# A two-layer graph kernel: one clamp per half row block, and its two adjacency slots handed back together

### What does this kernel compute?

```python
# layer 0
h = relu(layernorm(x))
x = x + ((adj == 1).astype(x.dtype) @ h + x)
# layer 1
h = relu(layernorm(x))
wh = h @ weight_w
e = (wh @ a_src)[:, None] + (wh @ a_dst)[None, :]
e = leaky_relu(e, negative_slope=0.01)
scores = where(adj > 0, e, -1e9)
x = x + softmax(scores, axis=1) @ wh + bias
```

### Which lines change?

Both quarters of a half row block are now waited for first, and then one instruction clamps all 4096 columns of it. It raises `clamped` by 2 at its end, where each of the two instructions raised it by 1 at its own end. The waits of `pack` (for both quarters) and of the loads (for quarter m - 4) are as before.

```diff
                     for q in range(2):
                         wait_apart(dve, adj_landed[2 * (r % 2) + q], (turn * NB + (r // 2 + 1)) * 16)
-                        nc.vector.tensor_scalar(
-                            clamped_adj[:, r % 2, q * HALF // 2:(q + 1) * HALF // 2, :].rearrange("p t i -> p (t i)"),
-                            adj_in[:, 2 * (r % 2) + q, :],
-                            0.0, 2.0, ALU.max, ALU.min, saturate=False).then_inc(clamped, 1)
+                    nc.vector.tensor_scalar(
+                        clamped_adj[:, r % 2, :, :].rearrange("p t i -> p (t i)"),
+                        adj_in[:, 2 * (r % 2):2 * (r % 2) + 2, :].rearrange("p s n -> p (s n)"),
+                        0.0, 2.0, ALU.max, ALU.min, saturate=False).then_inc(clamped, 2)
```

### What does the profiler show before the change?

One profiled execution on the slowest core, in us unless ns is written; L12 is line 12 of the kernel. 1 busy time (PEld: TensorE's weight loads), 2 busy tenths in 40 slices (PEclk: granted clock), 3 DMA queues, 4 the chain that ended last, 5 costly groups with the idle time before them and its releaser, 6 DMA issues. The chain is left out here.

```text
span 1428.9 us, 43236 instructions
## 1 busy us (share of the span) xinstructions
PE 1253.7 (88%) x16613; PEld 1208.4 (85%) x16613; DVE 1150.8 (81%) x2248; ACT 862.7 (60%) x1534; POOL 374.7 (26%) x469
## 2 busy tenths in 40 slices
PE   0678788899898989988787998999999999999997
PEld 0677677798788888887777888999999998999997
DVE  7878888988988998898887668888877776576764
ACT  3223221654365446442224988999999889898891
POOL 3224434432544255345434210111100000000000
PEclk9989988999999999999899999999999999999999
DMA  8799999999999999999994011111100000000000
GB/s 247 290 405 405 388 402 390 374 406 366 373 363 399 367 368 379 380 364 392 395 411 156 5 61 52 61 37 37 37 16 17 16 16 2 16 17 17 5 5 10
DMA packets 76450, 301.85 MB, mean 211 GB/s; under 512 B 31152, under 2 KB 37296, under 8 KB 43584
## 3 DMA queue, kind: packets, MB, share of 16 engines
q1 hardware_dynamic: 53152, 285.33, 52.0%
q10 hardware_dynamic: 23200, 15.13, 3.5%
HBM read 287.72 MB, written 12.71 MB: 210 GB/s over the span
## 5 line engine op out<-in xcount | busy, mean ns | idle before, releaser
L369 PE MATMUL psum<-gparts,arena 128*128 128x195 bf16 x7168 | 621.8, 249 | 15.8 <-issue 12.2
L369 PEld LDWEIGHTS psum<-gparts,arena 128*128 128x128 fp8e4 x7168 | 618.9, 98 | 18.4 <-issue 17.1
L318 ACT ACTIVATE arena<-arena,d_col 128x512 int8<-128x512 f32 x896 | 554.3, 709 | 55.2 <-DVE arena L350 52.7
L642 PE MATMUL psum<-arena 128*128 128x192 bf16 x4096 | 399.8, 261 | 30.5 <-DVE arena L460 25.7
L642 PEld LDWEIGHTS psum<-arena 128*128 128x128 fp8e4 x4096 | 367.5, 104 | 39.5 <-issue 32.7
L448 DVE TENSOR_SCALAR arena<-arena 128x2048 fp8e4<-128x2048 int32 x256 | 332.0, 1325 | 47.4 <-DMA arena<-adj 36.5
L628 PEld LDWEIGHTS psum<-pack,arena 128*128 128x128 fp8e4 x4096 | 116.3, 96 | 123.2 <-issue 122.3
L628 PE MATMUL psum<-pack,arena 128*128 128x16 bf16 x4096 | 121.9, 170 | 109.0 <-DVE arena L448 108.4
L326 DVE TENSOR_SCALAR arena<-words 128x512 uint16 (+1 forms) x448 | 105.3, 307 | 113.5 <-PE psum L369 109.0
L773 ACT ACTIVATE arena<-psum 128x512 uint16<-128x512 f32 x128 | 75.9, 593 | 183.5 <-PE psum L628 183.0
L460 DVE TENSOR_SCALAR arena<-arena 128x512 uint16<-128x512 uint16 x512 | 148.5, 350 | 17.3 <-ACT arena L773 17.2
(11 more groups left out here) (110 smaller groups left out, 806.9 us busy)
## 6 DMA issues: line engine op xcount, KB each, us to landing
arena<-adj SPq DMA_DIRECT2D x256, 1024.0 KB, 8.0
partial_sums<-gparts ACTq DMA_DIRECT2D x16, 390.0 KB, 7.3
arena<-partial_sums SPq DMA_DIRECT2D x8, 780.0 KB, 4.5
arena<-s_row SPq DMA_DIRECT2D x16, 256.0 KB, 3.5
gparts<-s_row ACTq DMA_DIRECT2D x9, 256.0 KB, 3.5
arena<-x ACTq DMA_DIRECT2D x16, 128.0 KB, 13.9
x_rows<-arena ACTq DMA_DIRECT2D x16, 128.0 KB, 9.5
wh_rows<-arena ACTq DMA_DIRECT2D x16, 128.0 KB, 17.9
```

The source lines that it names most:

```text
L318: last = nc.scalar.activation(sign[:, h % 2, k, :], s_rows[:, par, :], ACT.Sign, bias=d_col[:, t:t + 1])
L369: last = nc.tensor.matmul(psum[:, 4 * par + b, g * 3 * DE:(g + 1) * 3 * DE], m[:, slot, (h % 2) * HC + k, b * P:(b + 1) * P].bitcast(FP8), ...
L642: last = nc.tensor.matmul(psum[:, bank, 0:3 * D], m8[:, t, :], h_parts[:, tt, :, :].rearrange("p c d -> p (c d)"), start=(tt == 0), stop=( ...
```

### How long did it take before?

| | before |
|---|---|
| time, median of 3 runs | 1431.59 us (1431.3 to 1436.11) |
| profiled execution: time, span | 1430.73 us, 1428.9 us |
| TensorE busy | 1253.7 us (88%) |
| VectorE busy | 1150.8 us (81%) |
| ScalarE busy | 862.7 us (60%) |
| GpSimd busy | 374.7 us (26%) |
| clamp (L448), 256 instructions | 332.0 us busy, mean 1325 ns |
| idle of VectorE just before a clamp | 47.4 us, of it 36.5 us until a load of `adj` had landed |
| load of 1 MB of `adj`, issue to landing, median | 8.0 us |
| HBM traffic | read 287.72 MB, written 12.71 MB |

### Did it help?

Change in run time: +2.5%.

| | before | after |
|---|---|---|
| time, median | 1433.85 us (4 runs, 1431.3 to 1437.36) | 1468.87 us (4 runs, 1466.48 to 1474.01) |
| profiled execution: time, span | 1430.73 us, 1428.9 us | 1474.01 us, 1472.2 us |
| last quarter of `adj` landed at | 766.2 us | 808.6 us |

The changed kernel takes 1.0246 times as long, with a 95% interval of 1.0213 to 1.028: 35 us slower. In the profiled executions the spans differ by 43.3 us, and the last landing of a quarter by 42.4 us. So nearly all of it is lost while the adjacency is read; layer 1 takes what it took, within 1 us. The profiled execution of after is the slowest of its four, 5 us above the median, so the sums from its trace come to some 42 us where the medians differ by 35 us.

What follows compares the result with a forecast made beforehand. It took the DMA transfers to bound the kernel while the adjacency is read, VectorE close behind. Losses of 28 + 8 = 36 us, less some 4 us of the clamps' gain, made 32 us: 1463 us, between 1438 and 1490 us.

Steps and rivals of the forecast that it cites:

- the transfers bound the kernel: While the adjacency is read: DMA engines busy 0.98 to 1.00 at 375 to 392 GB/s set the pace, VectorE following closely.
- the slack of 4.9 us before and 1.1 us after, from 2 us of start-up: How late a clamp may start before the load queue runs dry, with some 2 us from issue to first data.
- 28 us in the turns with early layer 1 products, 8 us in the others, by VectorE's lumps: Transfer time lost when other VectorE work delays clamps: 3.5 us in each of 8 turns, 1 us in 8 others.
- the gain of the wide instruction, under 0.1 us per half: Merged clamp estimated at 2.3 us against 2.36 us for two, in 128 halves: 8 us of VectorE in all.
- The other side: Start-up well under 2 us, VectorE's delays made up within a half: queue never dry, only shorter clamps show, 1427 us.

### Why was the prediction right?

It forecast 1463 us, between 1438 and 1490 us, and slower with a chance of 0.79; measured were 1468.87 us against 1433.85 us. The mechanism that it named, slots that go back too late for the queue of loads, was right. That the number came so near is in part luck: the kernel before was not bound by the transfers in the way that it said, and two terms of its sum were wrong in opposite directions.

**The main cause.** A quarter's slot goes back later after its data has landed, so fewer bytes are queued when the next load is issued, and the DMA engines run short. With the changed code and eight slots the kernel took 1400.8 us; with the changed code, eight slots and only four quarters held at a time it took 1467.2 us; the kernel before with eight slots took 1402.7 us. So the whole 35 us are a matter of depth: with eight slots the change costs nothing that can be seen. With four slots, VectorE's idle time for loads ahead of a clamp rose from 36.5 to 120.9 us.

**How late the slots go back.** This table is worked out from the landings and the clamps in the traces (halves 16 to 119; times after the landing of the half's second quarter, means; "ahead" is the median time until the loads already queued have landed when the half's first load is issued). The kernels between the first and the last rows have one part of the change each: two clamps, begun in turn but handed back together, or two clamps that both wait for both quarters. The last column is the median time of each kernel.

```
                                  1st slot   2nd slot   mean    ahead   time us
before                             1.61       3.06      2.34    4.2     1433.8
handed back together only          2.77       2.77      2.77    3.5     1451.7
waiting for both only              2.48       3.79      3.13    3.8     1466.1
the change                         3.16       3.16      3.16    2.9     1468.9
both, in two instructions          3.60       3.60      3.60    2.5     1475.5
```

The times stand in the order of the mean of the two. The expectations for the single parts counted the first slot alone, and put its return at 0.5 us after the landing in the kernel before and 2.9 us in the changed one, where the table has 1.6 and 3.2 us. So they put the waiting for both quarters at 1445 to 1455 us. It took 1466.1 us, and the table shows both of its slots going back later than in the kernel before (2.48 and 3.79 us against 1.61 and 3.06 us).

**Step: "the transfers bound the kernel".** Half right. The DMA engines were 0.98 to 1.00 busy at 375 to 392 GB/s, and that was read as full. With the changed code and eight slots the same loads ran at 417 to 420 GB/s for seven slices of 35 us in a row. The kernel before was already losing 28 us to its four slots (1431.0 against 1402.7 us on one chip), with a busy share of 0.98 to 1.00.

And in the eight turns with early products of layer 1 (turns 5 to 12, counted from 0) it was not the loads that set the pace. From 400 to 600 us, which lies inside these turns, VectorE waited 2.5 us for loads ahead of its clamps in the kernel before, and 20.9 us after the change (us in total, times, longest):

```profile
DVE arena L448 <- DMA arena<-adj: 2.5, 3, 1.1
...
DVE arena L448 <- DMA arena<-adj: 20.9, 13, 3.9
```

With the changed code and eight slots it didn't wait for a load there, and a clamp started a mean of 11 to 12 us after its data had landed; VectorE was busy 91% of the time:

```profile
400.00:500.00 100.00, 90.74 (x1377) 86.92 (x1375) 91.15 (x174) 49.07 (x109) 50.94 (x55) 0.97 1.00 381
500.00:600.00 100.00, 89.27 (x1338) 85.21 (x1335) 91.02 (x177) 49.45 (x109) 50.09 (x58) 0.97 0.99 380
```

From the first clamp of one turn to that of the next, the eight turns took a mean of 48.3 us before, 50.9 us after and 47.4 us after with eight slots; turns 1 to 4, 13 and 14 took 43.6, 46.8 and 41.8 us. So in the turns with early products the kernel before was within 1 us a turn of what the same work takes when the loads are far ahead, and the change made the loads the slower ones there. The DMA share read 1.00 and 0.99 in these windows too, with data lying ready for 11 us: a share near one proves neither a full queue nor that the transfers are the limit.

**Step: the slack of 4.9 us before and 1.1 us after, from 2 us of start-up.** The direction holds, the sizes in part. Before the 2 us come off, the prediction has 6.9 us queued when the first load of a half is issued (8.1 less 1.2), and 3.1 us after the change (5.4 less 2.3), with VectorE in time; the traces have medians of 4.2 and 2.9 us. The kernel before rarely had the slack that the prediction gave it, as its first slot went back a mean of 1.6 us after the second landing, where a clamp at once would have handed it back 1.5 us before that landing (2.7 less 1.2). The threshold was wrong as well. It took a queue of 2 us as enough. From the traces before and after, the time between the landings of successive quarters, by how long the loads ahead of a quarter still had to run when it was issued (quarters 32 to 239):

```
queued ahead, us      before: quarters, mean gap us    after: quarters, mean gap us
under 1                 4, 4.68                         10, 4.19
1 to 2                  9, 3.99                         19, 3.66
2 to 3                 12, 3.75                         25, 3.15
3 to 4                 32, 3.20                         41, 3.28
4 to 5                 39, 2.79                         45, 2.86
5 and more            112, 2.63                         68, 2.72
```

In these two traces the gap is at its shortest only with some 5 us queued ahead, and with 3 to 4 us it is 0.6 us longer. No run set this queue by itself, so the table shows what goes together and not a threshold. One part may be seen in the landings themselves: a load ends on 16 DMA engines, and in the kernel before the last of them came a median of 1.7 us after the first. Engines that end early have work only if another load is queued. That this costs time is argued and not shown, and the spread is no fixed need: with eight slots it was 2.8 us. The Trainium skill, "DMA: Bandwidth & Descriptors", section "Why a DMA increments its semaphore by 16 and not by 1", says that a DMA runs on up to 16 engines that finish independently; the trace agrees, with 16 increments per load spread over that time. The Trainium skill, "DMA: Bandwidth & Descriptors", section "Anatomy of one DMA — SWDGE (gpsimd) path", puts the fixed cost of a DMA that GpSimd issues near 2.0 us. The loads of `adj` are issued by SyncE, and here the shortest load after the change took 4.5 us with about 2.7 us of transfer, which leaves an estimated 1.8 us.

**Step: 28 us in the turns with early layer 1 products, 8 us in the others, by VectorE's lumps.** The sum came near and the split was wrong, by errors that offset each other. From one turn's last landing to the next, a turn with early products went from 48.4 to 51.1 us, 2.7 us more where 3.5 us was charged, and one of the others, the first two turns left out, from 43.8 to 46.2 us, 2.4 us more where 1 us was charged. In the profiled executions that makes 21 us in the eight turns with early products and 21 us in the eight others, of which the second turn alone is 6.2 us (42.3 to 48.5 us). So the 28 us were 7 us too many and the 8 us were 13 us too few. The prediction counted only the halves in which VectorE is late. But after the change the clamp starts 0.14 us after the second landing, which is at once, in six of the eight halves of an ordinary turn (medians), and both slots go back 2.5 us after that landing. In the same six halves of the kernel before, the first slot went back 0.1 us before the second landing and the second slot 1.7 us after it (means). Every half hands its slots back later, not only the late ones.

**Step: the gain of the wide instruction, under 0.1 us per half.** It held: 2294 ns against 2.36 us. With both quarters waited for and both slots handed back together, one instruction in place of two gave 6.7 us (1475.5 to 1468.9 us); the estimate was 8 us.

**The other side** (the queue never runs dry, 1427 us) came true with eight slots, and went further: 1400.8 us.

### What carries over to other kernels?

When loads go through a small ring of slots, ask how long after landing each slot goes back and how many microseconds of transfer are still queued at that moment. Merging two consumers saves a little per instruction (here 0.05 us per half) and pays with the later return of both slots. Don't read a DMA share of 0.98 as "full": compare the rate with what the same loads reach with more slots, and look stage by stage whether data waits for the engines or the engines for data. Here twice the slots were worth 28 us to the kernel before, and made the merge harmless.

### What did the runs show of the hardware that was not expected?

- A busy share of 1.00 stood beside 392 GB/s (100 to 200 us, before), while with eight slots 1.02 stood beside 419 GB/s in the same window. The share was the same within 2%, the rate 7% apart. With two clamps that both wait for both quarters, 0.99 stood beside 366 GB/s.

```profile
100.00:200.00 100.00, 84.81 (x1325) 78.08 (x1323) 88.58 (x156) 29.41 (x52) 48.75 (x59) 0.93 1.02 419
...
100.00:200.00 100.00, 74.34 (x1091) 67.71 (x1087) 78.78 (x152) 25.36 (x43) 40.68 (x56) 0.90 0.99 366
```

- Why the gap between landings shrinks up to some 5 us queued ahead stays open: an estimated 1.8 us of start-up and perhaps the spread among the 16 engines are parts of it, and no run took them apart. So does why waiting for both quarters alone cost more (32 us) than handing back together alone (18 us) although its queue was slightly deeper when a half's first load was issued (3.8 against 3.5 us); the mean of both slots' return orders the two rightly, but that is a correlation over five kernels.

- TensorE's granted clock moved with the time: from 0.88 to 0.86 (100 to 200 us) and from 0.97 to 0.95 (300 to 400 us) by the change, and to 0.93 and 0.97 with the changed code and eight slots. Whether the lower clock adds to the loss or only follows from it was not taken apart.
